# Restacking transfers issued part by part, and two heads per column tile in probabilities times values

### What is the reference?

```python
# gated linear attention, end of it
rms = sqrt(mean(o * o, axis=-1) + EPS)
g = (x @ Wg).reshape(B, L, H, dv)
x1 = x + ((o / rms * g_norm_w) * g * sigmoid(g)).reshape(B, L, H * dv) @ Wo
# cross attention (16 heads, depth 8)
qh, kh, vh = split(xn2 @ wq.T + bq), split(ctx @ wk.T + bk), split(ctx @ wv.T + bv)
attn = softmax(einsum('bhqd,bhkd->bhqk', qh, kh) / sqrt(8))
x2 = x1 + einsum('bhqk,bhkd->bhqd', attn, vh).reshape(B, S, 128) @ wo.T + bo
# layer norm, top-1 routing, one expert (128 -> 512 -> 128, gelu) per token, residual
```

### What does the change do?

Four edits, and new lists for all engines:

- Restacking: the DMAs of a part are issued when that part is written, instead of all eight when the third is.
- Probabilities times values: two heads share a tile of columns (18 rows of output: both heads' 8 values and sum), as two accumulating matmuls on weights padded with zeros. Two sequences then fit in bank M, so that copy, transposes, reciprocal and division are done once per group of two.
- The copy `oc` of the attention's output to `o_sb` is gone: the square (ScalarE) and the gating product `gr` (now VectorE only) read PSUM.
- New order of the steps in each list; 90 fillers `fk` instead of 46 (17 of them behind the last ranking `rk:7`).

```diff
-        v_aug = [sb(f"v_aug{i}", [KEYS, GROUP, HEADS, DEPTH + 1]) for i in range(3)]
+        v_aug = [sb(f"v_aug{i}", [KEYS, GROUP * PAIRS, 2, WIDE]) for i in range(3)]
...
-            def oc(g):
-                copied(kind, eng, o_sb[:, :], G0[:, :]).then_inc(N["ocopy_set"], 1)
...
+                eng.activation(o_sq, G0, ACT.Square).then_inc(N["sq_set"], 1)
...
             def cq(g):
                 par = g % 2
-                sp.wait_ge(N["q3_set"], g + 1)
                 after(sp, N["t_done"], 4 * (g - 1))
-                for c in range(8):
-                    sp.dma_start(qs[par][c:P:8, :, :], q_part[Q_PART[c]][par][:, :]).then_inc(qs_in[par], 16)
+                for signal, part in (("q1_set", 0), ("q2_set", 1), ("q3_set", 2)):
+                    sp.wait_ge(N[signal], g + 1)
+                    for c in range(8):
+                        if Q_PART[c] == part:
+                            sp.dma_start(qs[par][c:P:8, :, :], q_part[part][par][:, :]).then_inc(qs_in[par], 16)
...
             def xt(g):
                 pe.wait_ge(N["xn1_set"], g + 1)
-                after(pe, N["ocopy_set"], g - 1)
+                after(pe, N["gate_set"], g - 1)
...
-                    for u in range(4):
-                        for i in range(4):
-                            mm = pe.matmul(M[TILE * i:TILE * i + DEPTH + 1, u * L:(u + 1) * L],
-                                           v_aug[g % 3][:, b, 4 * u + i, :], prob[b][:, 8 * (u % 2) + 4 * (u // 2) + i, :],
-                                           start=True, stop=True)
+                    for u in range(2):
+                        for j in range(2):
+                            for i in range(4):
+                                pair = 4 * u + i
+                                half, low = divmod(2 * pair + j, HALF_HEADS)
+                                at = (b * 2 + u) * L
+                                mm = pe.matmul(M[TILE * i:TILE * i + 2 * SUMS, at:at + L],
+                                               v_aug[g % 3][:, b * PAIRS + pair, :, :].rearrange("p j x -> p (j x)")
+                                               [:, 2 * SUMS * j:2 * SUMS * (j + 1)],
+                                               prob[b][:, 8 * (low // 4) + 4 * half + low % 4, :],
+                                               start=(j == 0), stop=(j == 1))
...
+            def gr(g):
+                dve.wait_ge(N["sq_set"], g + 1)
+                dve.wait_ge(N["silu_set"], g + 1)
+                after(dve, N["og_set"], g)
+                dve.tensor_tensor(gate, silu[g % 2][:, :], G0, ALU.mult).then_inc(N["gate_set"], 1)
```

More of the change, by code:

```diff
@@ L31 @@
 HALF_HEADS = HEADS // 2
+PAIRS = HEADS // 2
+SUMS = DEPTH + 1
+WIDE = 3 * SUMS
 EXPERTS, HIDDEN = 8, 512
@@ L62 @@
[L62 to L65, removed]
+    fa:0 fa:1 fa:2 fa:3 fa:4 xt:0 fa:5 fa:6 z:0 v:0 gg:0 fa:7 fa:8 fa:9 xt:1 fa:10 fa:11 v:1 z:1 kv:0 qk:0 gg:1
+    fa:12 fa:13 fa:14 sc:0 fa:15 fa:16 fa:17 fa:18 o:0 fa:19 fa:20 fa:21 ms:0 xt:2 fa:22 fa:23 v:2 z:2 wo:0 fa:24
@@ new lines @@
+    qk:1 gg:2 fa:25 fa:26 fa:27 sc:1 xt2:0 fa:28 fa:29 fa:30 q:0 o:1 kv:1 ms:1 fa:31 xt:3 fa:32 fa:33 v:3 z:3 wo:1
+    qk:2 gg:3 s0:0 fa:34 sc:2 xt2:1 fa:35 s1:0 q:1 fa:36 fa:37 o:2 kv:2 ms:2 xt:4 fa:38 s2:0 v:4 z:4 s3:0 fa:39 wo:2
+    qk:3 mt:0 t0:0 gg:4 s0:1 t1:0 sc:3 pv0:0 o:3 t2:0 s1:1 xt2:2 ms:3 xt:5 t3:0 q:2 s2:1 v:5 z:5 pv1:0 s3:1 kv:3
+    qk:4 pt:0 gg:5 mt:1 wo:3 t0:1 ot:0 sc:4 t1:1 xo:0 s0:2 o:4 xt2:3 t2:1 ms:4 s1:2 xt:6 pv0:1 s2:2 t3:1 q:3 z:6 v:6
+    s3:2 kv:4 pv1:1 qk:5 mt:2 gg:6 pt:1 t0:2 wo:4 ot:1 sc:5 xo:1 t1:2 o:5 xt2:4 s0:3 zt:0 q:4 t2:2 lg:0 ms:5 xt:7
@@ new lines @@
+    s1:3 t3:2 rk:0 z:7 v:7 s2:3 kv:5 pv0:2 s3:3 pv1:2 qk:6 mt:3 gg:7 wo:5 pt:2 t0:3 sc:6 ot:2 t1:3 xo:2 s0:4 t2:3
+    zt:1 o:6 xt2:5 lg:1 s1:4 q:5 ms:6 rk:1 t3:3 s2:4 pv0:3 qk:7 s3:4 pv1:3 kv:6 pt:3 sc:7 mt:4 ot:3 t0:4 wo:6 o:7
+    t1:4 xo:3 ms:7 fd:0 zt:2 t2:4 s0:5 xt2:6 fd:1 fd:2 lg:2 fd:3 t3:4 s1:5 fd:4 q:6 fd:5 fd:6 rk:2 fd:7 fd:8 fd:9
+    s2:5 fd:10 fd:11 kv:7 fd:12 fd:13 s3:5 pv0:4 pv1:4 mt:5 fd:14 fd:15 t0:5 pt:4 fd:16 wo:7 fd:17 ot:4 t1:5 fd:18
+    xo:4 fd:19 fd:20 fd:21 fd:22 zt:3 s0:6 t2:5 lg:3 fd:23 fd:24 fd:25 fd:26 s1:6 fd:27 fd:28 xt2:7 t3:5 fd:29 fd:30
@@ new lines @@
+    q:7 s2:6 fd:31 rk:3 fd:32 fd:33 fd:34 fd:35 fd:36 s3:6 pv0:5 pv1:5 fd:37 mt:6 fk:0 fd:38 fk:1 pt:5 t0:6 fd:39
+    fd:40 fd:41 fd:42 ot:5 fd:43 fk:2 t1:6 xo:5 fd:44 fd:45 fk:3 fk:4 fk:5 zt:4 fd:46 fd:47 t2:6 fk:6 fd:48 lg:4
+    fd:49 fk:7 s0:7 fd:50 fd:51 fd:52 fd:53 fk:8 rk:4 t3:6 s1:7 pv0:6 pv1:6 s2:7 fk:9 fk:10 s3:7 fk:11 pt:6 fk:12
+    fk:13 fk:14 fk:15 fk:16 fk:17 ot:6 fk:18 fk:19 fk:20 fk:21 fk:22 xo:6 mt:7 fk:23 fk:24 t0:7 fk:25 zt:5 fk:26
+    t1:7 lg:5 fk:27 t2:7 fk:28 t3:7 rk:5 fk:29 fk:30 pv0:7 pv1:7 fk:31 fk:32 fk:33 fk:34 fk:35 pt:7 fk:36 fk:37
@@ L66 @@
+    fk:38 fk:39 fk:40 ot:7 fk:41 fk:42 fk:43 fk:44 xo:7 fk:45 fk:46 fk:47 zt:6 fk:48 fk:49 fk:50 fk:51 lg:6 fk:52
+    fk:53 fk:54 fk:55 fk:56 fk:57 fk:58 rk:6 fk:59 fk:60 fk:61 zt:7 fk:62 fk:63 fk:64 fk:65 lg:7 fk:66 fk:67 fk:68
+    fk:69 fk:70 fk:71 fk:72 rk:7 fk:73 fk:74 fk:75 fk:76 fk:77 fk:78 fk:79 fk:80 fk:81 fk:82 fk:83 fk:84 fk:85 fk:86
+    fk:87 fk:88 fk:89
 """
 ORDER_ACT = """
-    p1:0 xt:0 p1:1 za:0 ga:0 gb:0 gc:0 dec:0 za:1 ga:1 p1:2 gd:0 gb:1 gc:1 oc:0 os:0 p1:3 xt:2 lm:0 za:2 dec:1 gd:1
@@ new lines @@
+    q2:1 os:2 k1:2 gd:3 lm:2 dec:3 v:4 za:4 mt:0 t0:0 ga:4 p2:2 t1:0 gb:4 gc:4 os:3 t2:0 xt2:2 lm:3 t3:0 dec:4 v:5
+    pv:0 za:5 va:3 gd:4 ga:5 mt:1 gb:5 t0:1 ot:0 p2:3 t1:1 gc:5 os:4 p3:0 gd:5 t2:1 xt2:3 lm:4 t3:1 za:6 k1:4 dec:5
+    pv:1 mt:2 ga:6 gb:6 ot:1 t0:2 p2:4 gc:6 t1:2 os:5 zt:0 q1:4 t2:2 re:0 lm:5 t3:2 za:7 v:7 k1:5 dec:6 gd:6 pv:2
+    p3:1 ga:7 mt:3 gb:7 t0:3 p2:5 ot:2 t1:3 dec:7 t2:3 xt2:5 os:6 gc:7 q1:5 lm:6 t3:3 gd:7 pv:3 k1:6 re:1 va:6 mt:4
+    p3:2 t0:4 ot:3 os:7 p2:6 t1:4 zt:2 t2:4 xt2:6 q1:6 re:2 q2:6 lm:7 t3:4 k1:7 p3:3 mt:5 va:7 t0:5 ot:4 t1:5 p2:7
@@ L77 @@
+    zt:3 t2:5 xt2:7 t3:5 p3:4 q1:7 pv:5 mt:6 re:3 t0:6 ot:5 t1:6 t2:6 re:4 t3:6 p3:5 pv:6 ot:6 mt:7 t0:7 t1:7 t2:7
+    re:5 t3:7 p3:6 ot:7 zt:6 p3:7 re:6 zt:7 re:7
 """
 ORDER_DVE = """
-    setm:0 n1:0 xn:0 set0:0 n1:1 v:0 sp:0 scan:0 xt:1 n1:2 v:1 u1:0 qk:0 qb:0 n1:3 mk:0 xn:2 k1:0 va:0 n1:4 n1:5
-    scan:1 kr:0 og:0 set3:0 v:2 x1:0 qk:1 qb:1 xn2:0 mk:1 scan:2 qr:0 q2:0 q3:0 xt:3 n1:6 k1:1 va:1 kr:1 u2:2 qk:2
-    x1:1 s0:0 mk:2 scan:3 s1:0 q1:1 qr:1 s2:0 q3:1 gr:2 s3:0 v:4 mp:0 va:2 kr:2 sp:4 qk:3 x1:2 s0:1 mk:3 s1:1 pv0:0
@@ L87 @@
-    o21:5 mp:6 ot:5 x2:5 f2:3 f0:4 xb:6 f3:4 s0:7 o20:6 s1:7 s2:7 o21:6 s3:7 mp:7 x2:6 f2:4 f0:5 f3:5 o20:7 f2:5
-    z3:6 o21:7 ot:7 x2:7 f0:6 z3:7 f3:6 f2:6 f0:7 f2:7 f3:7
+    n1:0 xn:0 n1:1 set0:0 xn:1 v:0 n1:2 scan:0 xt:1 n1:3 v:1 n1:4 qk:0 qb:0 n1:5 mk:0 n1:6 scan:1 va:0 setm:0 gr:0
+    xt:2 kr:0 og:0 set3:0 x1:0 qk:1 xn2:0 scan:2 mk:1 q1:0 qr:0 q2:0 gr:1 va:1 xt:3 kr:1 og:1 n1:7 x1:1 qk:2 xn2:1
+    s0:0 scan:3 mk:2 q1:1 qr:1 s1:0 gr:2 va:2 xt:4 s2:0 kr:2 s3:0 mp:0 qk:3 x1:2 mk:3 s0:1 sp:4 scan:4 gr:3 s1:1
@@ new lines @@
+    xt:5 q1:2 qr:2 s2:1 s3:1 k1:3 mp:1 o2:0 kr:3 qk:4 x1:3 scan:5 mk:4 x2:0 s0:2 gr:4 s1:2 xt:6 s2:2 q1:3 qr:3 v:6
+    s3:2 mp:2 va:4 qk:5 kr:4 o2:1 x1:4 mk:5 x2:1 xt2:4 s0:3 gr:5 f0:0 xt:7 s1:3 qr:4 f3:0 s2:3 f2:0 scan:6 s3:3 mp:3
+    va:5 kr:5 qk:6 x1:5 o2:2 mk:6 scan:7 x2:2 zt:1 s0:4 f0:1 s1:4 f3:1 qr:5 s2:4 gr:6 qk:7 s3:4 mp:4 o2:3 kr:6 mk:7
+    f2:1 x1:6 gr:7 x2:3 s0:5 f0:2 s1:5 qr:6 f3:2 s2:5 s3:5 mp:5 f2:2 pv:4 kr:7 o2:4 x1:7 x2:4 s0:6 f0:3 s1:6 k3:7
+    s2:6 f3:3 qr:7 s3:6 mp:6 xb:6 o2:5 xy:3 z3:4 f2:3 x2:5 zt:4 f0:4 xb:7 f3:4 f2:4 s0:7 s1:7 s2:7 o2:6 s3:7 mp:7
@@ L89 @@
+    x2:6 zt:5 f0:5 f3:5 f2:5 pv:7 o2:7 xy:6 x2:7 f0:6 f2:6 f3:6 xy:7 f0:7 f2:7 f3:7
 """
 ORDER_POOL = """
[L91 to L94, removed]
@@ L95 @@
-    k2:6 sc:1 k3:6 tb:2 os:7 xy:2 z3:3 xb:5 u2:7 gr:7 og:7 xy:3 k2:7 sc:2 xn2:7 q3:7 tb:3 z3:4 sc:3 xy:4 tb:4 z3:5
-    tb:5 sc:4 xy:5 xb:7 sc:5 xy:6 xy:7 tb:6 sc:6 sc:7 tb:7
+    setp:0 setv:0 sp:0 sel:0 setc:0 u1:0 sp:1 xn:2 u2:0 setv:1 wog:0 xn:3 k2:0 k3:0 u1:1 sp:2 qb:1 u2:1 u1:2 q3:0
+    setv:2 xn:4 u2:2 sp:3 qb:2 k3:1 u1:3 q3:1 u2:3 og:2 k2:2 xb:0 qb:3 xn:5 xn2:2 u1:4 xb:1 k3:2 xn:6 og:3 q2:2 q3:2
+    qb:4 sp:5 u2:4 xn2:3 k2:3 u1:5 k3:3 xb:2 xy:0 q2:3 og:4 q3:3 z3:0 qb:5 xn:7 u2:5 xn2:4 k2:4 k3:4 sp:6 xb:3 tb:0
@@ L97 @@
+    og:5 q2:4 u1:6 q3:4 u2:6 qb:6 sp:7 z3:1 xn2:5 xy:1 k2:5 k3:5 sc:0 q2:5 u1:7 q3:5 qb:7 og:6 u2:7 xb:4 tb:1 z3:2
+    xn2:6 xb:5 k2:6 k3:6 xy:2 tb:2 q3:6 sc:1 og:7 k2:7 z3:3 sc:2 xn2:7 q2:7 tb:3 q3:7 xy:4 sc:3 tb:4 sc:4 z3:5 tb:5
+    xy:5 sc:5 z3:6 z3:7 tb:6 sc:6 tb:7 sc:7
 """
 ORDER_SP = """
-    rest:0 ctx:0 ctx:1 ck:0 init:0 we:0 cq:0 ctx:2 init:1 we:1 ck:1 cq:1 init:2 init:3 ctx:3 ck:2 ctx:4 cq:2 init:4
-    init:5 we:2 we:3 ck:3 init:6 ctx:5 init:7 cq:3 st:0 we:4 ck:4 ctx:6 ctx:7 cq:4 we:5 st:1 ck:5 cq:5 ck:6 we:6
@@ L101 @@
-    cq:6 st:2 ck:7 st:3 cq:7 st:4 we:7 st:5 st:6 st:7
+    rest:0 ctx:0 ctx:1 init:0 init:1 init:2 ctx:2 ck:0 cq:0 ck:1 ctx:3 we:0 cq:1 init:3 init:4 ck:2 cq:2 init:5 we:1
```

(113 more changed lines are left out.)

38 lines of the change are left out of this document (6 added, 32 removed).

### What did one profiled run look like?

The page is one execution under the profiler, slowest core; times in us unless marked ns, Lnnn a source line. Parts: engine busy times, 40 slices in busy tenths (PEclk is TensorE's granted clock), DMA queues, the critical chain, the costliest instruction groups (busy, mean ns, idle before and its releaser), DMA issues.

```text
span 253.3 us, 6654 instructions
## 1 busy us (share of the span) xinstructions
PE 217.6 (86%) x2410; PEld 159.2 (63%) x2410; DVE 153.5 (61%) x437; ACT 148.7 (59%) x308; POOL 153.1 (60%) x217
## 2 busy tenths in 40 slices
PE   1688889999997996997998999799899874999990
PEld 0555455667776774776777767556565432899980
DVE  3368788798977796978879786664663530022130
ACT  2477867777987786878787645434555231444410
POOL 0304935756768399399986997245238972045664
PEclk9999999999999999999999999999999999799996
DMA  6600026655035855034532243135301215810100
GB/s 228 220 0 0 4 70 173 170 119 165 15 98 153 218 164 150 17 88 122 154 97 56 73 132 94 55 72 151 108 3 47 81 64 141 213 38 28 36 26 22
DMA packets 32913, 24.48 MB, mean 97 GB/s; under 512 B 11825, under 2 KB 29619, under 8 KB 32880
## 3 DMA queue, kind: packets, MB, share of 16 engines
q1 hardware_dynamic: 31600, 21.18, 30.5%
q0 software_dynamic: 1280, 2.87, 3.4%
HBM read 9.88 MB, written 6.32 MB: 64 GB/s over the span
## 4 chain that ended last, share of the span: by engine, by line
PE 58%; issue 13%; POOL 9%; DVE 9%; DMA 4%; ACT 3%; SPq 2%; POOLq 0%; DVEq 0%; ACTq 0%
PE bank_m L879 4%; PE bank_g L946 4%; PE bank_s L973 3%; PE bank_s L821 3%; PE bank_g L740 3%; PE bank_g L753 3%; PE bank_t L851 3%; POOL y L516 3%; PE bank_m L889 2%; PE bank_g L710 2%; PE bank_k L773 2%; POOL slots L642 2%; PE bank_g L763 2%; PE bank_g L717 2%; PE bank_m L984 2%
## 5 line engine op out<-in xcount | busy, mean ns | idle before, releaser
L1224 DVE TENSOR_REDUCE max_neg<-bank_s 128x8 f32<-128x960 f32 x30 | 34.5, 1152 | 10.7 <-PE bank_s L821 10.7
L1090 ACT ACTIVATE prob<-bank_t 120x1024 f32<-120x1024 f32 x30 | 30.7, 1022 | 14.6 <-PE bank_t L861 14.3
L642 POOL DMA_INDIRECT slots<-rows,to_slot x16 | 16.6, 1036 | 5.2 <-issue 5.2
L821 PE MATMUL bank_s<-ks,qs 64*128 64x120 bf16 x240 | 11.5, 214 | 7.5 <-issue 6.2
L879 PE MATMUL bank_m<-prob,v_aug 120*9 120x128 f32 x512 | 17.0, 273 | 0.4 <-ACT prob L1090 0.4
L821 PEld LDWEIGHTS bank_s<-ks,qs 64*128 64x128 bf16 x240 | 6.9, 94 | 14.0 <-issue 12.5
L483 POOL TENSOR_SCALAR xn<-x_all,mv,rs 128x128 f32<-128x128 f32 x12 | 10.0, 842 | 9.2 <-ACT rs L1014 9.2
L946 PE MATMUL bank_g<-warm 128*128 128x512 bf16 x54 | 15.4, 380 | 0.0
L879 PEld LDWEIGHTS bank_m<-prob,v_aug 120*9 120x9 f32 x512 | 12.4, 90 | 4.8 <-issue 2.9
L630 POOL TENSOR_TENSOR pool_pause<-mh 128x1 f32<-128x1 f32 x18 | 3.9, 218 | 18.7 <-DVE silu L1316 14.9
L951 PE MATMUL bank_k<-warm 128*128 128x512 bf16 x46 | 13.5, 380 | 0.0
(11 more groups left out here) (202 smaller groups left out, 633.8 us busy)
## 6 DMA issues: line engine op xcount, KB each, us to landing
qs<-q_part SPq DMA_DIRECT2D x64, 64.0 KB
ks<-k_part SPq DMA_DIRECT2D x64, 60.0 KB, 2.1
slots<-empty SPq DMA_DIRECT2D x8, 258.0 KB, 3.4
wi_e<-in_wi SPq DMA_DIRECT2D x8, 256.0 KB, 3.4
wo_e<-in_wo SPq DMA_DIRECT2D x8, 256.0 KB, 3.8
o_work<-slots SPq DMA_DIRECT2D x8, 130.0 KB, 2.9
out<-rows SPq DMA_DIRECT2D x8, 128.0 KB, 2.1
att<-slots SPq DMA_DIRECT2D x8, 128.0 KB, 2.9
```

The lines of the kernel that those rows point to most:

```text
L642: pool.indirect_dma_start(out=slots, out_offset=bass.IndirectOffsetOnAxis(ap=to_slot[par][:, b:b + 1], axis=0), in_=rows[par][:, b, :], in ...
L821: mm = pe.matmul(SU(g, unit)[:, half, j * KEYS:(j + 1) * KEYS], qs[par][stack_rows, 4 * u + j, b * L:(b + 1) * L], ks[par][stack_rows, 4 * ...
L1090: act.activation(prob[b][:, 8 * u:8 * u + 8, :].rearrange("p h t -> p (h t)"), TU(g, unit)[0:KEYS, :, :].rearrange("p a t -> p (a t)"), AC ...
L1224: dve.tensor_reduce(max_neg[:, b, :, 4 * u:4 * u + 4], SU(g, unit)[:, :, 0:4 * KEYS].rearrange("p a (h k) -> p a h k", h=4), AX.X, ALU.max ...
```

### How long did it take before?

| what | us |
|---|---|
| median of 3 (lowest, highest) | 256.25 (255.45, 258.83) |
| the profiled execution, and its span | 255.14, 253.3 |
| busy: TensorE, VectorE, ScalarE, GpSimd | 217.6, 153.5, 148.7, 153.1 |
| share of the chain that ended last: TensorE, issue, GpSimd, VectorE | 58%, 13%, 9%, 9% |

### Did it help?

The kernel now needs 2.8% less time.

The changed kernel takes 247.47 us (median of 10 runs; before 255.90 us, median of 10): a ratio of 0.9716, with a 95% interval of 0.9665 to 0.9766. It is 2.8% faster, some 7.2 us by the ratio. The ratio compares undisturbed executions alone and the medians take in all, so the medians lie further apart (8.4 us). The profiled execution took 246.14 us with a span of 244.3 us, 9.0 us less than the span of before.

A forecast was written before the change was run, and what follows sets the result against it. No single engine was taken as the bound mid-kernel; the chain hops between TensorE, VectorE, ScalarE and GpSimd. 256.25 - 3.8 (start) - 3.5 (groups) + 0.3 (end) gives about 249.3 us, range 243 to 255.5.

The forecast's parts named there:

- the start: First scores, waiting for the queries' restacking: six issues of about 0.64 us leave the chain, some 3.8 us, counted once.
- the work per group: All groups: fewer transposes and copies, gating product moved from GpSimd to VectorE; 3 to 4 us gained as loads are spread.
- the end: Last scatter and reading back stay; the 17 fillers behind the last ranking run mostly beside it, may cost 0.3 us.
- once the pipeline is full a transfer is ready ahead of its use: Restacking transfers after the start: no further wait to remove, so the 3.8 us gain is counted once.
- The rival, VectorE as the bound: Groups: gating products of 1.7 us hold the bank, eight delays of about 1 us; 257 to 262 us; slower given 0.07.

The follow-up runs named there:

- both named edits: Kernel before, in its old lists and with the copy to o_sb kept, given restacking issued part by part and two heads per column tile: 252.42 us, ratio 0.9896.

### Why was the prediction right, and in which of its steps it was wrong?

Forecast were 249.3 us and "faster"; measured were 247.47 us, 0.9716 of before (0.9665 to 0.9766). The direction and the total were right. The sum that led there had one term for the start, one for the work per group and one for the end, and none of the three had the size that the runs showed: the first was too large, the second too small and the third had the other sign. That they add up to nearly the right time is in part luck.

**The main cause** is the work taken off every group, and its largest single part is the copy of the linear attention's output from PSUM to SBUF, which is gone. With that copy alone put back into the changed kernel it took 251.68 us, 0.9897 of before (0.9794 to 1.0000), against 247.47 us and 0.9716. That is 4.2 of 8.4 us by the medians, 4.6 of 7.2 us by the ratios and 3.7 of 9.0 us by the spans of the traces: about half of the gain. The copy took 0.6 us on ScalarE and stood between the output's matmuls and the square, which the mean, the logarithm, the gate, the output projection and x1 wait for; x1 was 3.25 us later in the last group, and the end with it.

The traces divide the gain. They are read from the first mask (VectorE's masking of group 0's attention) to the last x2 (the sum behind the last group's cross attention), each step a kernel that was run: before 176.75 us; transfers part by part 175.73; two heads per tile as well 173.93; new lists as well, with the gating product on VectorE, 172.48; copy gone as well 169.70. So 1.0, 1.8, 1.45 and 2.8 us, together 7.05. Outside of this stretch the start gained 1.2 us, the routing lost 1.1 us and the experts gained 1.85 us. These are single traces: with the 17 fillers behind the last ranking taken out, which changes nothing in this stretch, it took 170.27 us instead of 169.70, so terms of about 1 us are sizes, not proofs.

**The start, 3.8 us.** The step was: only two transfers are issued after the third part instead of eight, which takes six issues off the chain, once, at the first scores. The place was right for the changed kernel, the size was not. With all eight transfers issued behind the third part again it took 249.26 us (0.9771, interval 0.9626 to 0.9916); TensorE then waited 1.00 us for the queries at the first scores, and with the early issue it waited for none. So 1.0 us left the chain and not 3.8: the first scores stand behind other work in TensorE's list, which the step left out. Put into the kernel before alone, the early issue gave 252.43 us (0.9867, interval 0.9759 to 0.9976), 2.8 us by the medians (255.20 us before, measured beside it), but 1.0 us in the traces from the first mask to the last x2. The first transfers were issued 3.3 us earlier and the first scores came 1.4 us earlier, 0.7 us of it from before any transfer. There the gain was lost by group 5 and came back at the scores of group 6 (159.52 against 160.78 us), so in the old lists "once the pipeline is full a transfer is ready ahead of its use" probably did not hold to the end; in the new lists it did.

**The work per group, 3 to 4 us.** The step added up busy time (copies 9.5 us, transposes 5 us) and took a share of it "as loads are spread". That treated the copies of the attention's output and those of the probabilities' sums alike. They weren't: the first is worth 2.8 us in the traces and some 4 us by the medians, because everything behind it in the group waits for it; halving the second and its transposes is worth 1.8 us in the traces. The term was mis-sized: about 6 us in the traces, of which the lists have 1.5 us. The medians do not show the 1.8 us. With both named edits in the old lists the kernel took 252.42 us, no better than with the transfers alone, and with two heads per tile alone 256.75 us (1.0075 of before, interval 1.0007 to 1.0143). In both of these traces the first mask came 1.7 to 2.1 us later than in the kernel before, behind the same TensorE instructions with longer durations; whether that belongs to the edit stays open.

**The lists.** The prediction gave them no term, and they hardly needed one. At equal code (both named edits, the copy kept) the kernels with the old and the new lists took 252.42 and 251.68 us, 0.9896 and 0.9897 of before; the gating product's move to VectorE is in this step and was not isolated. In the traces the new lists bring the last group's x1 6.2 us earlier, 2.4 us of it at the first mask, and give the rest back: from the first mask to the last x2 they win 1.45 us, and from there to the last routing index they lose 1.5 us. At the start they may help: the first mask came at 20.77 to 21.25 us in the four traces with the new lists, which have seven fillers ahead of the first projections, and at 21.29 to 24.12 us in the four with the old ones.

**The end, +0.3 us.** The step was: the 17 fillers behind the last ranking run beside the last scatter and may cost a little. They do, 0.3 us until the experts' first transposes, but what they bring is larger. They close TensorE's idle time before the experts' tokens, 2.99 us in the kernel before and 2.44 us in the changed kernel without them. Without them the first expert's eight matmuls took 3.52 us, with them 1.99 us, before 3.61 us; the granted clock was 0.81 in the stretch without them and 1.00 with them, that is, part of it at 1.2 instead of 2.4 GHz. From the last x2 to the end they save 1.45 us (53.83 against 55.28 us). In one other kernel without them the clock fell a few us earlier, while TensorE was at work on other fillers, and the eight matmuls kept 1.99 us, so the price isn't paid every time. By the medians removing the 17 costs 0.9 us (248.36 against 247.47 us), which alone wouldn't be beyond noise. The Trainium skill, "TensorE: Matmul & The Clock Gate", Part 1, says that the engine's clock has two states and that activity is what releases the slow one; by that rule idle time ahead of the experts costs time inside them, and the two traces with 2.44 and 2.99 us of idle time agree.

**The rival, VectorE as the bound.** It was priced with gating products of 1.7 us, from the one that had run on VectorE before. They took 678 ns from PSUM, and VectorE's total stayed at 153.7 us (before 153.5). With the copy put back, the same product read from SBUF took 681 to 1,158 ns, so the 1.7 us was no property of the engine alone.

### What carries over to other kernels?

Before adding up the busy time that an edit removes, follow each removed instruction to what waits for it: a copy of 0.6 us between two dependent steps of every group was worth 2.8 us in the traces, the transposes and copies that stood beside the chain 1.8 us. Issuing a transfer earlier is worth no more than the wait that it removes, and that wait depends on what else stands in the list of the engine that waits: here 1.00 us at the first scores in one list, and near the end in the other. And where TensorE stands idle before the next phase, look at the first matmuls of that phase for the price, not at the wait alone.

### What did the runs show of the hardware?

- Eight DMA issues on SyncE took 5.02 to 5.06 us in seven of eight groups of the kernel before and in six of eight of the changed one, 0.6 us each, whether they waited for all parts or were issued part by part; in the other groups about 6 us. Issuing early moves this block, it doesn't shorten it.
- The gating product of 128x512 on VectorE took 655 to 689 ns with one operand in PSUM and 681 to 1,158 ns with both in SBUF; before, 1,757 ns in its one instance, also with both in SBUF. What it shared with others in the slow cases wasn't isolated.
- TensorE's first matmuls vary in length from trace to trace. The two decay projections of group 0 (256 columns) took 1.19 us in the kernel before, and with seven fillers ahead of them 0.67 us in the changed kernel and 0.90 to 1.11 us in the three made from it. The four matmuls of the gate of group 0 took 1.91 us in the kernel before and 1.25 us in the one with the early transfers alone, with the same instructions ahead of them. The granted clock in the rows reads 1.00 in all of these stretches, so there only the durations tell it.
